# Ordering the edges with one comparison per node tile, predicated copies, and edge lists loaded first

**Trace summary.** The page is one execution under the profiler, slowest core; times in us unless marked ns, Lnnn a source line. Parts: engine busy times, 40 slices in busy tenths (PEclk is TensorE's granted clock), DMA queues, the critical chain, the costliest instruction groups (busy, mean ns, idle before and its releaser), DMA issues. The chain is left out here.

```text
span 6800.7 us, 67183 instructions
## 1 busy us (share of the span) xinstructions
PE 4218.3 (62%) x17688; PEld 2962.0 (44%) x17688; DVE 3416.7 (50%) x8306; ACT 1926.0 (28%) x5034; POOL 3019.3 (44%) x3030
## 2 busy tenths in 40 slices
PE   0023467777777579395766585455466994677659
PEld 0001244444444367244444474334335883445436
DVE  7800468888888622534645303463243113455347
ACT  0000046666666322103333212000012221344321
POOL 0777023333333045406666364666622443566510
PEclk9985678888888689697877697777676997799879
DMA  1001023333334157343334532333533563333220
GB/s 41 3 17 26 13 72 101 96 101 95 101 97 99 27 176 206 91 151 106 89 89 88 82 89 70 105 92 91 90 39 113 185 194 91 102 86 88 74 40 19
DMA packets 364970, 600.62 MB, mean 88 GB/s; under 512 B 122866, under 2 KB 248938, under 8 KB 361218
## 3 DMA queue, kind: packets, MB, share of 16 engines
q0 software_dynamic: 162496, 359.47, 22.1%
q1 hardware_dynamic: 202102, 236.87, 11.3%
HBM read 517.27 MB, written 78.63 MB: 88 GB/s over the span
## 5 line engine op out<-in xcount | busy, mean ns | idle before, releaser
L1736 POOL DMA_INDIRECT g0e_got<-g_table,g0e_rc x496 | 474.0, 956 | 1080.4 <-DVEq L1896 730.4
L1489 POOL DMA_INDIRECT g1e_got<-g_table,g1e_rc x496 | 491.6, 991 | 458.8 <-DMA g1e_rc<-rec_dst 219.2
L1489 POOL DMA_INDIRECT g2e_got<-g_table,g2e_rc x496 | 478.3, 964 | 278.6 <-issue 140.6
L1489 POOL DMA_INDIRECT g3e_got<-g_table,g3e_rc x440 | 429.1, 975 | 340.0 <-PE g3e_pa L1545 129.2
L1545 PE MATMUL g2e_pa<-g2e_got,g2e_placew 128*125 128x256 f32 x992 | 334.3, 499 | 372.3 <-DVEq L1647 259.6
L1824 PE MATMUL g0e_spread<-g0e_expanded,g0e_by_tile 128*125 128x512 bf16 x992 | 417.2, 512 | 178.7 <-ACT g0e_spaced L1773 144.2
L257 POOL DMA_INDIRECT rec_dst<-bydst_rc,bydst_sloti x391 | 402.9, 1031 | 271.5 <-DVEq L450 150.3
L2698 PE MATMUL f_p<-f_xt,f_w1s 128*128 128x256 f32 (+1 forms) x2176 | 498.0, 386 | 38.2 <-issue 23.9
L2709 PE MATMUL f_p<-f_w2s,f_hid 128*128 128x256 f32 (+1 forms) x2176 | 497.5, 386 | 33.8 <-ACT f_hid L2729 23.7
L1773 ACT ACTIVATE g0e_spaced<-g0e_spread 125x512 bf16<-125x512 f32 x992 | 499.4, 628 | 20.8 <-remote 7.5
L2729 ACT ACTIVATE f_hid<-f_p,f_b1s 128x256 f32<-128x256 f32 (+1 forms) x544 | 248.6, 471 | 857.1 <-PE f_p L2698 477.6
(11 more groups left out here) (659 smaller groups left out, 8243.4 us busy)
## 6 DMA issues: line engine op xcount, KB each, us to landing
f_w1s<-in_L_ffn_W SPq DMA_DIRECT2D x32, 1024.0 KB
f_w2s<-in_L_ffn_W SPq DMA_DIRECT2D x32, 1024.0 KB
g_table<-g1t_out SPq DMA_DIRECT2D x25, 896.0 KB
f_w1s<-in_L_ffn_w SPq DMA_DIRECT2D x40, 512.0 KB
f_w2s<-in_L_ffn_w SPq DMA_DIRECT2D x40, 512.0 KB
f_results<-f_y SPq DMA_DIRECT2D x88, 224.0 KB
f_b2s<-in_L_ffn_b SPq DMA_DIRECT2D x80, 128.0 KB
f_w1s<-in_L_ffn_w SPq DMA_DIRECT2D x9, 1024.0 KB
```

Source lines behind the costliest of these rows:

```text
L1489: pool.indirect_dma_start(got[:, g % GOTS, j, :], None, table, bass.IndirectOffsetOnAxis(rc[:, g * GT + j, idx:idx + 1], 0))\
L1736: pool.indirect_dma_start(got[:, s, j, :], None, table, bass.IndirectOffsetOnAxis(rc[:, sl, j, R_IDX:R_IDX + 1], 0)).then_inc(got_in[s], 16)
```

**Starting point.**

| what | us |
|---|---|
| time, median of 3 runs (6788.0 to 6793.44) | 6793.22 |
| the profiled execution's own time | 6802.41 |
| its span | 6800.7 |
| VectorE starts on the edge lists' padding | 19.4 |
| VectorE starts on the list by destination | 30.7 |
| first scatter of the list by destination | 170.5 |
| VectorE is done with the list by source | 302.5 |
| last scatter of the list by destination | 693.7 |
| first gather of the first graph layer | 901.5 |

**Computes.**

```python
E = 50000; N = 3125
# layer 0 (attention), 1 (relations), 2 (weighted sum): by destination
agg = jax.ops.segment_sum(msgs, edge_dst, num_segments=N)   # msgs from x[edge_src]
# layer 3 (attention): by source
msg = e[:, None] * h[dst]
h_prime = jax.ops.segment_sum(msg, src, num_segments=n)
```

**Change tried.** The stage that loaded X and made the constants is gone; its parts lie in the ordering stage, the loads of the first edge lists ahead of that of X. The node tile of an edge is found by a multiplication and a shift; per tile one comparison gives the membership and, by its accumulated sum, the count. A slot is put in place by a predicated copy of the running sum instead of a product and a sum. The list by destination is placed in two halves of its columns (196 and 195), and its scatter may start after the first; the list by source is placed in whole columns. The run of tiles for each group comes from one broadcast comparison and one reduction. GpSimd, not VectorE, fills the padding records, and these name rows spread over the nodes instead of row 0. Membership is kept in f32 instead of bf16.

```diff
-def setup_stage(nc, R, x):
...
+    def load(self, sp):
+
+        for to, of, landed_in in [(self.ki, self.key, self.keyed)] + [(to, of, self.loaded) for to, of in self.inputs()]:
+            for own in spans(127):
+                sp.dma_start(to[own, :], of[0:127 * EC].rearrange("(p c) -> p c", c=EC)[own, :]).then_inc(landed_in, 16)
+            sp.dma_start(to[127:128, 0:TAIL], of[127 * EC:E].rearrange("(p c) -> p c", p=1)).then_inc(landed_in, 16)
...
+            sp.wait_ge(sorts[0].padded, 1)
+            sorts[0].load(sp)
+            for own in spans(P):
+                sp.dma_start(R.X[own, :].rearrange("p (t d) -> p t d", d=D),
+                             x.rearrange("(t p) d -> p t d", p=P)[own, :, :]).then_inc(x_loaded, 16)
+            for n, b in enumerate(sorts):
+                sp.wait_ge(made_empty, n + 1)
+                sp.dma_start(b.rec[0:b.units * 128, :].rearrange("(p c) r -> p (c r)", p=128),
+                             b.empty[:, :, :].rearrange("p c r -> p (c r)")).then_inc(b.emptied, 16)
+            for b in sorts[1:]:
                 sp.wait_ge(b.padded, 1)
-                for to, of in b.inputs():
-                    for own in spans(127):
-                        sp.dma_start(to[own, :], of[0:127 * EC].rearrange("(p c) -> p c", c=EC)[own, :]).then_inc(b.loaded, 16)
-                    sp.dma_start(to[127:128, 0:TAIL], of[127 * EC:E].rearrange("(p c) -> p c", p=1)).then_inc(b.loaded, 16)
-
-            sp.wait_ge(made_empty, 1)
-            for b in sorts:
-                sp.dma_start(b.rec[0:b.units * 128, :].rearrange("(p c) r -> p (c r)", p=128),
-                             empty[b.words][:, :, :].rearrange("p c r -> p (c r)")).then_inc(b.emptied, 16)
+                b.load(sp)
...
+            for b in sorts:
+                pool.memset(b.empty[:, :, :], 0).then_inc(cleared, 1)
+            for n, b in enumerate(sorts):
+                pool.wait_ge(cleared, n + 1)
+                numbers = b.empty[:, :, R_IDX].rearrange("p (a e) -> p a e", e=PADS)
+                pool.iota(numbers, pattern=[[0, b.units // PADS], [1, PADS]], base=0, channel_multiplier=N // 128)
+                if b.words == REC:
+                    rows = b.empty[:, :, R_ROW].rearrange("p (a e) -> p a e", e=PADS)
+                    pool.iota(rows, pattern=[[0, b.units // PADS], [8, PADS]], base=0, channel_multiplier=8 * (N // 128))
+                    pool.memset(b.empty[:, :, R_KEY], N)
+                    pool.memset(b.empty[:, :, :].bitcast(F32)[:, :, R_HI], float(DIGIT - 1))
+                pool.memset(b.empty[:, :, :].bitcast(F32)[:, :, b.loc], NOWHERE)
+                pool.drain().then_inc(made_empty, 1)
...
+                if n == HALF // BATCH:
+                    pool.wait_ge(b.slotted, 2)
                 b.scatter(pool, scattered[n % BATCHES], BATCH)
...
-                dve.wait_ge(b.loaded, 48 * len(b.inputs()))
+                dve.wait_ge(b.keyed, 48)
                 dve.tensor_copy(b.kf[:, :], b.ki[:, :])
-                dve.tensor_copy(b.rc[:, :, R_IDX], b.gi[:, :])
-                if b.relation is not None:
-
-                    dve.tensor_copy(b.rc[:, :, R_KEY], b.ki[:, :])
-                    dve.tensor_scalar(run[:, 0, :], b.gi[:, :], 8.0, None, ALU.mult)
-                    dve.drain()
-                    dve.tensor_tensor(b.rc[:, :, R_ROW], run[:, 0, :], b.ri[:, :], ALU.add)
-                    dve.tensor_copy(rcf[:, :, R_REL], b.ri[:, :])
-                    dve.tensor_copy(rcf[:, :, R_W], b.wf[:, :])
-                dve.drain()
-                dve.tensor_copy(loc, b.kf[:, :])
-                dve.memset(gef[:, 0, :], 1.0)
-
+                dve.drain()
+                dve.tensor_scalar(worki[:, :], b.kf[:, :], 4195.0, None, ALU.mult)
+                dve.drain()
+                dve.tensor_scalar(worki[:, :], worki[:, :], 19, None, ALU.arith_shift_right)
+                dve.drain()
+                dve.tensor_copy(tiles[:, :], worki[:, :])
+                dve.drain()
                 for tile in range(NT):
-                    dve.tensor_scalar(gef[:, (tile + 1) % 2, :], b.kf[:, :], float(P * (tile + 1)), None, ALU.is_ge)
-                    dve.drain()
-                    dve.tensor_tensor(inb[:, tile, :], gef[:, tile % 2, :], gef[:, (tile + 1) % 2, :], ALU.subtract)
-                    dve.scalar_tensor_tensor(out=loc, in0=gef[:, (tile + 1) % 2, :], scalar=-float(P),
-                                             in1=loc, op0=ALU.mult, op1=ALU.add)
-                    dve.drain()
-                    dve.tensor_reduce(b.cnt[:, tile:tile + 1], inb[:, tile, :], AX.X, ALU.add)
+                    dve.tensor_scalar(inb[:, tile, :], tiles[:, :], float(tile), 0.0, ALU.is_equal, ALU.add,
+                                      accum_out=b.cnt[:, tile:tile + 1])
                 dve.drain().then_inc(b.counted, 1)
...
+                for at in (slice(0, HALF), slice(HALF, EC)) if n == 0 else (slice(0, EC),):
+                    width = at.stop - at.start
+                    for tile in range(NT):
+                        begin = first[:, tile:tile + 1] if at.start == 0 else run[:, tile, HALF - 1:HALF]
+                        if n > 0:
+                            count = whole[:, tile % 2, :]
+                        elif at.start == 0:
+                            count = run[:, tile, 0:width]
+                        else:
+                            count = work[:, (tile % 2) * HALF:(tile % 2) * HALF + width]
+                        dve.tensor_tensor_scan(count, one[:, at], inb[:, tile, at], begin, ALU.mult, ALU.add)
+                        dve.drain()
+                        dve.copy_predicated(slot[:, at], inb[:, tile, at].bitcast(U32), count)
+                    dve.drain()
+                    if at.start == 0:
+
+                        dve.wait_ge(b.loaded, 48 * len(b.inputs()))
+                        dve.tensor_copy(b.rc[:, :, R_IDX], b.gi[:, :])
+                        if b.words == REC:
+                            dve.tensor_copy(b.rc[:, :, R_KEY], b.ki[:, :])
+                            dve.tensor_scalar(work[:, :], b.gi[:, :], 8.0, None, ALU.mult)
+                            dve.tensor_scalar(worki[:, :], loc, 5462.0, None, ALU.mult)
+                            dve.drain()
+                            dve.tensor_tensor(b.rc[:, :, R_ROW], work[:, :], b.ri[:, :], ALU.add)
+                            dve.tensor_copy(rcf[:, :, R_REL], b.ri[:, :])
+                            dve.tensor_scalar(worki[:, :], worki[:, :], 16, None, ALU.arith_shift_right)
+                            dve.drain()
+                            dve.tensor_copy(rcf[:, :, R_W], b.wf[:, :])
+                            dve.tensor_copy(rcf[:, :, R_HI], worki[:, :])
+                            dve.drain()
+                            dve.scalar_tensor_tensor(out=rcf[:, :, R_LO], in0=rcf[:, :, R_HI], scalar=-float(DIGIT),
+                                                     in1=loc, op0=ALU.mult, op1=ALU.add)
+                    places(at)
+                    dve.drain().then_inc(b.slotted, 1)
+
                 runs = b.units * 128 // b.grain
-                dve.memset(tf[:, :], 0.0)
-                for tile in range(NT - 1):
-                    dve.drain()
-                    dve.scalar_tensor_tensor(out=tf[:, 0:runs], in0=gid[:, 0:runs], scalar=endg[:, tile:tile + 1],
-                                             in1=tf[:, 0:runs], op0=ALU.is_ge, op1=ALU.add)
+                past = inb[:, :, :].rearrange("p t c -> p (t c)")[:, 0:runs * (NT - 1)].rearrange("p (r t) -> p r t", t=NT - 1)
+                dve.tensor_tensor(past, gid[:, 0:runs].rearrange("p (r a) -> p r a", a=1).broadcast_to([128, runs, NT - 1]),
+                                  endg[:, 0:NT - 1].rearrange("p (a t) -> p a t", a=1).broadcast_to([128, runs, NT - 1]), ALU.is_ge)
+                dve.drain()
+                dve.tensor_reduce(tf[:, 0:runs], past, AX.X, ALU.add)
                 dve.drain()
                 dve.tensor_copy(b.tile_of[:, :], tf[:, 0:runs])
-
-                dve.memset(gef[:, 0, :], 1.0)
-                dve.memset(slot[:, :], 0.0)
-                dve.drain()
-                for tile in range(NT):
-                    k = tile % 2
-                    dve.tensor_tensor_scan(run[:, k, :], gef[:, 0, :], inb[:, tile, :], first[:, tile:tile + 1], ALU.mult, ALU.add)
-                    dve.drain()
-                    dve.tensor_tensor(run[:, k, :], run[:, k, :], inb[:, tile, :], ALU.mult)
-                    dve.drain()
-                    dve.tensor_tensor(slot[:, :], slot[:, :], run[:, k, :], ALU.add)
-                dve.drain()
-
-
-                dve.tensor_copy(uniti[:, :], slot[:, :])
-                dve.tensor_scalar(spill[:, :], spill[:, :], float(b.units * 128), None, ALU.add)
-                dve.drain()
-                dve.tensor_scalar(uniti[:, :], uniti[:, :], 7, None, ALU.arith_shift_right)
```

(125 more changed lines are left out.)

9 lines of the change are left out of this document (1 added, 8 removed).

**Estimate beforehand.** The prediction took VectorE's ordering of the edges to set the pace of the first 302.5 us. From 6793 us it took 126 for ordering and 20 for padding: 6647 us, range 6600 to 6695.

**After the run.** Faster: a run takes 2.0% less time than it did.

| what | before | after |
|---|---|---|
| time, median of 10 and of 9 runs, us | 6794.18 | 6664.7 |
| ratio, with its 95% interval | | 0.9804 (0.9794 to 0.9814) |
| the profiled execution's own time, us | 6802.41 | 6656.25 |
| VectorE starts on the list by destination | 30.7 | 3.8 |
| VectorE is done with the list by destination | | 95.4 |

The kernel became faster by 1.96%, which is 133 us (126 to 140) of 6794. Of that, 120.2 us are there when the first graph layer begins to gather. One of the nine runs after took 14182.17 us, in a slow state with a granted clock of 0.27 against 0.81 to 0.82 in the others, and the ratio leaves it out.

A forecast was written before the change was run, and what follows sets the result against it.

The forecast's parts named there:

- What VectorE does: Ordering of both edge lists: compare 0.55, scan 1.03, copy 0.57 us; lists 90 and 80 us; end near 176 instead of 302.5.
- The step that failed: Stretch after ordering, 344 to 726 us: keeps its length beside the scatter and moves with its start; ordering ends 126 us earlier.
- That second clause: GpSimd's scatter of the first list: starts near 60 instead of 170.5 us, about as much earlier as the stretch after ordering.
- Padding spread over the rows: Late in the third layer's padding groups: unused record slots naming different rows instead of row 0 save 20 us over two layers.
- The rival way to a slower kernel: Predicated copy in ordering takes 4 us instead of 0.57: 50 add 172 us, time 6819 us; slower by over 0.2% given 0.03.

**Why the prediction came close, and which step of it failed.**

The measured 6664.7 us lies 18 us above the 6647 that were predicted, within the range of 6600 to 6695, and faster had the most weight.

**What VectorE does: held.** The prediction put the comparison with its sum at 0.55 us, the running sum at 1.03 and the predicated copy at 0.57. They took 0.56 (and 0.08 to read the sum), 1.02 and 0.60 us. The first list took 91.6 us where 90 were predicted, the second 74 where it said 80, and VectorE began at 3.8 where it said 6. So ordering ended 132.7 us earlier; 126 were predicted. The scatter's start near 60 was 62.1.

**The step that failed: the block behind the ordering keeps its length and moves with its start, so the 126 us of ordering carry the sum.** From ordering's end to the first gather the block (normalization, the tables of the first layer, the first mixer) took 611 us against 599 before, so the first gather moved by 120.2 us, not by 132.7. That is only 12 us off, but the reason was wrong. With the list by source placed 122 us later and the scatter left alone, the first gather came only 17.2 us later and the kernel lost 18 us. With the scatter alone held back, so that it ended 93.8 us later while ordering ended on time, the first gather came 70.4 us later and the kernel lost 76 us. With the scatter made to wait for the whole first list it ended 30.2 us later, and the first gather came 23.5 us later. The prediction did say that the stretch crawls beside the scatter and that the scatter starts about as much earlier. That second clause is why its sum came near, and in part by luck: the scatter's start, from 170.5 to near 60, would have given 110 us by itself and the sum used ordering's 126, between which the 120.2 fell. A kernel that sped up only the second ordering would have been misjudged.

**The main cause of the 133 us: the scatter of the list by destination starts 108.4 us and ends 105.3 us earlier (last issue at 588.4 instead of 693.7), and the block before the first layer crawls (its steps wait 5 to 10 us for each other) until some 25 us after its last issue.** Without the scatter the normalization took 22 us instead of 122, the 25 tables behind it 43 instead of 270, and the first gather came at 425.5 instead of 781.3, at the same busy time of VectorE. The crawl's end, the first table from which on they follow each other without a gap, moved from 726.3 to 614.8, or 111.5 us. By then three tables of the second set of 25 were done where none was before, which at 2.65 us a table are about 8 of the 8.7 us that are left of the 120.2.

As an estimate from the runs, a microsecond of the scatter's end is worth about 0.77 us (70.4 / 93.8 = 0.75 and 23.5 / 30.2 = 0.78). One of ordering's end is worth about 0.22: in the run with the late ordering the scatter also ended 12.6 us earlier, so (17.2 + 0.77 x 12.6) / 122. For the change that gives 0.77 x 105.3 + 0.22 x 132.7 = 110 of the 120 us, 81 of them by the scatter. The other 10 are not assigned.

Where the scatter's 108 us come from: with the halves taken out its first issue is at 88.7 instead of 62.1, so 26.6 are theirs. VectorE begins 26.9 us earlier, since the lists come ahead of X and GpSimd fills the padding; no run took these two apart. The remaining 54.9 are cheaper counting and placing: from VectorE's start to the first issue 139.8 us before, and 84.9 with the halves taken out.

**Padding spread over the rows: right in kind, too large.** The prediction gave it 20 us over two layers. With row 0 put back the DMA share late in the third layer went from 0.33 to 0.98, as its reading implied, but the second and third layers took only 2 and 6 us longer, 8 in all, and the 2 are within what runs with the same padding differ by. The timed difference, 15 us, has intervals that touch, so it bounds the term only loosely. Why so busy a DMA costs so little is not shown.

**The sum.** Predicted: 126 + 20 = 146. Measured: 132.7 for ordering, less 12.5 by which the block grew, and 8 for the padding are 128.2 of the 133; some 5 us stay unassigned, within the interval of the ratio. The rival way to a slower kernel, a predicated copy of 4 us, did not occur; the largest here was 0.60 us.

**What stays open** is by which path GpSimd's indirect DMAs hold up the others. Reads in place of the writes left the crawl as it was (first gather at 783.1), so the writes to HBM are not needed for it; no run took the issue itself apart from the transfers. The trace of the changed kernel narrows it: TensorE's matmuls for the first five tables of the second set were over by 590.25, and VectorE took the second, third and fourth at 595.16, 605.66 and 614.76, with no indirect DMA left to issue after 588.4. Nor does every such stream do it: in the third layer GpSimd issued 181 gathers in 260 us, 1.44 us apart, and VectorE took TensorE's results 0.4 us behind the matmuls. Those gathers move rows of 1 KB where the scatter's records have 32 B; whether that, or something else in the block, makes the difference is not shown.

**What to carry to other kernels.**

Where several engines do little in a long stretch and the lengths of their instructions do not account for it, look for what runs beside the stretch the whole time, and take that away once before deciding which start it depends on. Delay the two candidates one at a time: here 122 us on one cost 18 us, and 94 us on the other cost 76. Work that feeds such a background stream deserves to come first, even at a higher total cost, as the halves did (0.77 instead of 0.60 us a copy, and 21 us gained).

**What the runs showed of the hardware.**

**A stream of small indirect DMAs from GpSimd can stretch the time between other engines' steps.** With 391 of them running in the block before the first layer, 1.35 us apart, ScalarE's evacuations stayed 0.38 us long but came 5.6 us apart instead of without a gap (25 in 8.84 us); tables that take 1.75 us each without it came 11.2 us apart; and the effect lasted some 25 us beyond the last issue. DMA was 0.03 to 0.10 busy, so bandwidth is not what ran out. Work of VectorE alone was not stretched: beside the same stream it was busy for 100.87 of 108 us in the second ordering. Nor is it so wherever GpSimd issues indirect DMAs. In the third layer, by stage and in the timeline:

```profile
4440.00:4700.00 260.00, 137.22 (x480) 106.82 (x480) 93.83 (x293) 0.72 (x3) 171.97 (x181) 0.76 0.32 91
```

```profile
4458.86 1.96 PE L1560 MATMUL g2e_pa<-g2e_got,g2e_placew 128*125 128x256 f32 x8 [1.76 <-DVEq L1662]
...
4461.19 0.42 DVE L1661 TENSOR_TENSOR g_acc<-g_acc,g2e_pa 125x256 f32 x1 [0.73 <-issue]
```

Here gathers of 1 KB rows are issued 1.44 us apart, and VectorE's sum starts 0.4 us behind the matmuls it waits for.

The Trainium skill, page "SBUF — State Buffer", section "Who interferes with whom", says that TensorE and ScalarE never wait on anyone for SBUF ports; the trace of the crawl is in line with that, as ScalarE's evacuation itself is not longer, and this speaks against the ports as the path.

**VectorE and GpSimd seem to collide at the start.** The timeline of the changed kernel, while GpSimd fills the padding records, and later, without it:

```profile
2.41 3.40 POOL L313 MEMSET bydst_empty<- 128x3968 int32 x1
...
3.80 2.99 DVE L366 CAST bydst_kf<-bydst_ki 128x391 f32<-128x391 int32 x1 [1.72 <-DMA bydst_ki<-in_dst]
...
5.75 0.83 POOL L313 MEMSET bysrc_empty<- 128x880 int32 x1
...
6.54 1.18 POOL L317 IOTA bydst_empty<- 128x496 int32 x1
6.88 4.59 DVE L368 TENSOR_SCALAR sort_worki<-bydst_kf 128x391 int32<-128x391 f32 x1
...
95.45 0.36 DVE L366 CAST bysrc_kf<-bysrc_ki 128x391 f32<-128x391 int32 x1
95.89 0.36 DVE L368 TENSOR_SCALAR sort_worki<-bysrc_kf 128x391 int32<-128x391 f32 x1
```

A cast of 0.36 us took 2.99 and a multiplication of 0.36 us took 4.59, about 7 us in all, straight on the path to the scatter's start. No run took GpSimd's fills away. The Trainium skill, in the same section of that page, says that the two engines share a pair of ports, that when VectorE works in a mode that takes two ports the one which issues first holds the pair for its whole instruction while the other fully blocks, and that casts and multiplications by a scalar can enter such a mode; these two lines are in line with it.

**Many reads of one row keep the DMA engines busy without moving more.** They were 0.98 busy at 80 GB/s where padding named row 0, and 0.33 at 97 GB/s where it named different rows, in stretches of 41 us at the end of the third layer's gathers, each with 31 issues.
